# Attention of 32 heads: three more heads with one-copy gathering, V slices and one pair's projections moved, the centring of rows from ScalarE to VectorE

### What is the reference?

```python
h = _layernorm(x, ln1_g, ln1_b)
q, k, v = ((h @ w).reshape(B, S, 16, 64) for w in (sa_wq, sa_wk, sa_wv))
attn = softmax(einsum('bihd,bjhd->bhij', q, k) * 64 ** -0.5)
x = einsum('bhij,bjhd->bihd', attn, v).reshape(B, S, 1024) @ sa_wo + sa_bo + x
h = _layernorm(x, ln2_g, ln2_b)      # then cross-attention, ln3, feed-forward
```

### Which lines change?

Heads 0, 13 and 14 join PLAIN. The projections of pair 7 move from (11,7), (12,0), (12,7), (13,0) to (11,7), (12,0), (12,1), (12,7), both halves of k first, and GpSimd splits the weights of pair 8 in two heads instead of one. The V slices move one head earlier, except those of group 4 (the first of batch 1), which go two to a head into heads 14 and 15, and the first two of group 1, both in head 1; stores and loads of V move with them. The 16 row tiles that ScalarE centred in heads 12 and 29 are centred by VectorE.

```diff
...
 
-        PLAIN = (11, 12, 29, 30)
+        PLAIN = (0, 11, 12, 13, 14, 29, 30)
         STEPS = {5: 0, 6: 1, 7: 2}
...
         NQ = 4
-        BY_HALVES = (0, NP - 1, NP)
 
         def proj_of(g, n):
-            return ((("k", 0), ("q", 0), ("k", 1), ("q", 1)) if g in BY_HALVES else
+            return ((("k", 0), ("q", 0), ("k", 1), ("q", 1)) if g % NP == 0 else
                     (("k", 0), ("k", 1), ("q", 0), ("q", 1)))[n]
...
 
-        V_AT = {(0, 0): (0, 0, 1), (0, 1): (0, 1, 0), (0, 2): (0, 2, 3), (0, 3): (0, 3, 2)}
+        for n in range(NQ):
+            del PROJ_AT[2 * (NP - 3) + 1 + (n + 1) // 2, 7 * ((n + 1) % 2)]
+        for n, (at_tile, bank) in enumerate((((NH - 5, 7), 3), ((NH - 4, 0), 2), ((NH - 4, 1), 0), ((NH - 4, 7), 3))):
+            PROJ_AT[at_tile] = [(NP - 1, n, bank)]
+
+        V_AT = {(0, 0): (0, 0, 1), (0, 1): (0, 1, 0), (0, 2): (0, 2, 3), (0, 3): (0, 3, 2), (1, 1): (1, 0, 0), (1, 5): (1, 1, 3), (14, 1): (4, 0, 0), (14, 5): (4, 1, 3), (15, 1): (4, 2, 0), (15, 5): (4, 3, 3)}
         for u in range(1, US):
-            for i in range(4):
-                V_AT[4 * (u - 1) + i + 1, 1] = (u, i, 0)
+            if u != 4:
+                for i in range(4):
+                    if u > 1 or i > 1:
+                        V_AT[4 * (u - 1) + i, 1] = (u, i, 0)
 
...
 
-            at = [(0, t - 1)] if h == 0 and t < 5 else [(h, 1)] if t == 1 else []
+            at = [(0, t - 1)] if h == 0 and t < 5 else {1: [(h, 1)], 6: [(h, 5)]}.get(t, [])
             return [V_AT[a] for a in at if a in V_AT]
...
                 if p > 0:
-                    if (h - 1, 1) in V_AT:
-                        store_v(*V_AT[h - 1, 1][:2])
+                    for at in ((h - 1, 1), (h - 1, 5)):
+                        if at in V_AT:
+                            store_v(*V_AT[at][:2])
                     if p == NP - 1:
...
                         load_w(p + 2)
-                    if p % 2 and p // 2 + 2 < US:
-                        load_wv(p // 2 + 2)
-                    sp.wait_ge(s_op, 4 * (h - 1))
-                    load_wo(h)
-                    if (h, 1) in V_AT:
-                        store_v(*V_AT[h, 1][:2])
                     if p % 2 == 0:
                         stored(h // 4)
                         sp.wait_ge(s_pv, 8 * (h - 1))
                         load_v(h)
+                    elif p // 2 + 2 < US:
+                        load_wv(p // 2 + 2)
+                    sp.wait_ge(s_op, 4 * (h - 1))
+                    load_wo(h)
                     sp.wait_ge(s_pv, 8 * h)
                     load_v(h + 1)
                 if p == 1:
                     load_x(1)
+                for at in ((h, 1), (h, 5)):
+                    if at in V_AT and h > 0:
+                        store_v(*V_AT[at][:2])
                 if p == GS - 2:
...
                 g = h // 2 + 2
-                if g in (NP, NP + 1):
+                if g == NP + 1:
                     if h % 2:
                         split_w(g, 1)
                         split_w(g, 0)
                 elif g < GS:
                     split_w(g, 1 - h % 2)
-                if h % 4 == 0 and 0 < h < HS - 4:
-                    split_v(h // 4 + 1)
+                if h % 4 == 3 and h < HS - 8:
+                    split_v(h // 4 + 2)
                 if h > 0:
...
                             pe.wait_ge(a_op, 4 * (h - 2) + 3)
-                            if h == NH - 3:
-                                pe.wait_ge(d_hl, 6)
                         project_v(u, i, W[:, bank, :])
                     for g, n, bank in [] if t == 7 and early(h) else PROJ_AT.get((h, t), []):
-                        if (h, t) == (NH - 3, 0):
-                            pe.wait_ge(d_hl, 6)
+                        if t == 1:
+                            pe.wait_ge(a_op, 4 * (h - 2) + 3)
                         elif t == 0 and h == NH - 2:
...
                             if turns is TURN_X:
-                                pe.wait_ge(a_z, 4 + 4 * (c // 2))
+                                pe.wait_ge(d_z, 12 + 4 * (c // 2))
                                 turn_rows(W[:, bank, :], X[:, 1, :, :], c // 2, c % 2).then_inc(s_tr, 1)
...
 
-            def less_mean(to, b, t, signal):
-
-                n = NT * b + t
-                nc.scalar.activation(to, X[:, b, t, :], ACT.Identity, bias=mr[:, n:n + 1], scale=rs[:, n:n + 1]).then_inc(signal, 1)
-
             def centre(n):
...
                         gain(c // 2, c % 2, W[:, bank, :])
-
-                    if h == NH - 4 and t < 4:
-                        act.wait_ge(d_rs, 4)
-                        for i in (2 * t, 2 * t + 1):
-                            less_mean(X[:, 1, i, :], 1, i, a_z)
-                    if (h, t) == (HS - 3, 2):
-                        act.wait_ge(d_lr, 2)
-                        act.wait_ge(s_qkv, NQ * GS)
-                        act.wait_ge(p_wv, US)
-                    if h == HS - 3 and 2 <= t < 6:
-                        for i in (2 * t - 4, 2 * t - 3):
-                            less_mean(z0[:, i, :], 0, i, a_lz)
                     exp(h, t)
...
                         dve.wait_ge(d_rs, 3)
-                        V.scalar_tensor_tensor(mr[:, NT:2 * NT], mv[:, NT:2 * NT, 0], -1.0, rs[:, NT:2 * NT],
-                                               ALU.mult, ALU.mult).then_inc(d_rs, 1)
+                    if h == NH - 4 and t < 4:
+                        for i in (2 * t, 2 * t + 1):
+                            centre(X[:, 1, i, :], X[:, 1, i, :], NT + i, d_z)
                     if (h, t - 1) in TURN_X:
...
                         invert_sd(0)
+                    if (h, t) == (HS - 3, 2):
+                        dve.wait_ge(s_qkv, NQ * GS)
+                        dve.wait_ge(p_wv, US)
+                    if h == HS - 3 and 2 <= t < 6:
+                        for i in (2 * t - 4, 2 * t - 3):
+                            centre(z0[:, i, :], X[:, 0, i, :], i, d_lz)
                     if (h, t - 1) in TURN_Z:
                         c, bank = TURN_Z[h, t - 1]
                         split_z(c // 2, c % 2, W[:, bank, :])

...
```

More of the change, by code:

```diff
@@ L155, in build_block @@
         s_pre = sem("s_pre"); a_pre = sem("a_pre"); a_cnd = sem("a_cnd")
-        d_st = sem("d_st"); d_mv = sem("d_mv"); a_sd = sem("a_sd"); d_rs = sem("d_rs"); d_z = sem("d_z"); a_z = sem("a_z")
+        d_st = sem("d_st"); d_mv = sem("d_mv"); a_sd = sem("a_sd"); d_rs = sem("d_rs"); d_z = sem("d_z")
         s_tr = sem("s_tr"); a_h = sem("a_h"); a_hh = sem("a_hh"); d_hl = sem("d_hl")
@@ L265, in z_done @@
         def z_done(eng, n):
-            if n < 6:
-                eng.wait_ge(a_lz, 4 * n + 4)
+            if 2 <= n < 6:
+                eng.wait_ge(a_lz, 4 * n - 4)
             else:
-                eng.wait_ge(d_lz, 4 * n - 20)
+                eng.wait_ge(d_lz, 4 * n + 4 if n < 2 else 4 * n - 12)
         block = ctx.enter_context(nc.Block())
@@ L465, in split_w @@
                 pool.wait_ge(m_w[m], 16 * (g + 1))
-                if g - 1 in BY_HALVES:
+                if g % NP == 1:
                     pool.wait_ge(s_qkv, NQ * g - m)
@@ L612, in project @@
                 m = "qk".index(kind)
-                if n == 0 or proj_of(g, n - 1)[0] != kind and (n < 2 or g not in BY_HALVES):
+                if n == 0 or proj_of(g, n - 1)[0] != kind and (n < 2 or g % NP):
                     pe.wait_ge(p_w[m], g + 1)
@@ L834, in _ @@
                             pe.wait_ge(d_hl, 4 + 2 * (h - NH + 4) + 1)
+                        elif h > 0 and (h, 5) in V_AT:
+                            u, i, _ = V_AT[h, 5]
+                            pe.wait_ge(a_v, 4 * u + i + 1)
                         project(g, n, W[:, bank, :])
@@ L1014, in gain_x @@
                 if c in (4, 6):
-                    act.wait_ge(s_qkv, NQ * NP - 6 + c)
+                    act.wait_ge(s_qkv, NQ * NP - 3 + c // 2)
                 nc.scalar.copy(hT[0][:, k, by_col(n)], bank).then_inc(a_hh, 1)
@@ L1088, in centre @@
                     t = 4 * (n % 2) + i
-                    less_mean(z[:, t, :], b, t, a_lz)
+                    nc.scalar.activation(z[:, t, :], X[:, b, t, :], ACT.Identity, bias=mr[:, NT * b + t:NT * b + t + 1],
+                                         scale=rs[:, NT * b + t:NT * b + t + 1]).then_inc(a_lz, 1)
             def gate(F):
```

### What does the profiler show before the change?

The page is one execution under the profiler, slowest core; times in us unless marked ns, Lnnn a source line. Parts: engine busy times, 40 slices in busy tenths (PEclk is TensorE's granted clock), DMA queues, the critical chain, the costliest instruction groups (busy, mean ns, idle before and its releaser), DMA issues.

```text
span 1009.1 us, 29717 instructions
## 1 busy us (share of the span) xinstructions
PE 958.4 (95%) x12770; PEld 740.4 (73%) x12770; DVE 794.1 (79%) x900; ACT 651.6 (65%) x1199; POOL 435.7 (43%) x408
## 2 busy tenths in 40 slices
PE   7999999999999999999999999988999999999997
PEld 5667776766777766776676777665687989888887
DVE  4688888889988888888888889887959898454333
ACT  4767677777786777776777767886754454433322
POOL 5115554465544356755445654442442355700000
PEclk9999999999999999999999999999999999999999
DMA  8695466466354646635573664584110001100000
GB/s 185 177 190 144 107 119 135 81 142 144 68 135 84 163 91 143 131 71 127 103 155 74 125 148 85 106 215 80 49 44 1 1 21 44 43 1 21 22 22 22
DMA packets 178116, 96.29 MB, mean 95 GB/s; under 512 B 141120, under 2 KB 158016, under 8 KB 177600
## 3 DMA queue, kind: packets, MB, share of 16 engines
q1 hardware_dynamic: 177984, 94.38, 42.1%
HBM read 56.60 MB, written 12.58 MB: 69 GB/s over the span
## 4 chain that ended last, share of the span: by engine, by line
PE 47%; issue 23%; POOL 16%; ACT 9%; DVE 5%; ACTq 0%; POOLq 0%; DVEq 0%
PE W L682 12%; PE SC L762 8%; PE SC L653 6%; PE W L772 4%; POOL X L507 4%; POOL QKT L453 4%; PE W L940 3%; PE W L619 3%; ACT f_raw L1055 3%; PE SC L750 2%; PE W L629 2%; POOL OTF L495 2%; POOL QKT L450 2%; ACT PR L1026 2%; ACT OTF L1041 1%
## 5 line engine op out<-in xcount | busy, mean ns | idle before, releaser
L1026 ACT ACTIVATE PR<-SC,nmax 128x1024 f32<-128x1024 f32 x256 | 285.7, 1116 | 140.4 <-DVE nmax L1278 136.2
L1278 DVE TENSOR_REDUCE nmax<-SC 128x1 f32<-128x1024 f32 x256 | 304.5, 1206 | 80.9 <-PE SC L653 79.8
L1283 DVE STREAM_TRANSPOSE PR<-PR 128x1024 f32<-128x1024 f32 x256 | 314.1, 1234 | 13.6 <-ACT PR L1026 3.2
L682 PE MATMUL W<-PR,V 32*64 32x256 f32 x8192 | 241.0, 379 | 2.1 <-DVE QKT L1255 1.0
L653 PE MATMUL SC<-QKT 64*128 64x512 f32 x768 | 226.2, 418 | 6.5 <-ACT PR L1026 6.5
L653 PE MATMUL SC<-QKS 64*128 64x512 f32 x768 | 225.5, 417 | 5.7 <-ACT PR L1026 5.7
L682 PEld LDWEIGHTS W<-PR,V 32*64 32x64 f32 x8192 | 186.5, 132 | 51.2 <-issue 27.3
L507 POOL TENSOR_TENSOR X<-f_raw,X 128x512 f32<-128x512 f32 x128 | 161.4, 1288 | 145.0 <-ACT f_raw L1055 145.0
L653 PEld LDWEIGHTS SC<-QKT 64*128 64x128 f32 x768 | 131.1, 185 | 39.1 <-ACT PR L1026 18.1
L653 PEld LDWEIGHTS SC<-QKS 64*128 64x128 f32 x768 | 131.0, 185 | 38.3 <-ACT PR L1026 19.3
L495 POOL TENSOR_TENSOR OTF<-OTF 128x512 f32<-128x512 f32 x28 | 36.2, 1292 | 199.4 <-ACT OTF L1043 199.4
(11 more groups left out here) (139 smaller groups left out, 1614.6 us busy)
## 6 DMA issues: line engine op xcount, KB each, us to landing
V<-scratch_v SPq DMA_DIRECT2D x128, 256.0 KB, 5.0
QKS<-QKT SPq DMA_DIRECT2D x96, 256.0 KB, 4.0
scratch_v<-VST SPq DMA_DIRECT2D x32, 256.0 KB, 3.6
wo<-in_L_xattn_sa_wo_dram SPq DMA_DIRECT2D x64, 64.0 KB, 3.4
f_raw<-in_L_xattn_ff_w_dram SPq DMA_DIRECT2D x12, 256.0 KB, 3.0
X<-in_x_dram SPq DMA_DIRECT2D x4, 512.0 KB, 5.0
w_raw<-in_L_xattn_sa_wk_dram SPq DMA_DIRECT2D x16, 128.0 KB, 4.1
w_raw<-in_L_xattn_sa_wq_dram SPq DMA_DIRECT2D x16, 128.0 KB, 3.6
```

Source lines behind the costliest of these rows:

```text
L682: last = mm(W[cols, a, on:on + 2 * P], V4[s][rows, blk, :], PR[rows, NT * s:NT * s + NT, Q * blk:Q * blk + Q], start=(blk < 2), stop=(blk ...
L1026: nc.scalar.activation(PR[:, NT * s + t, :], SC[t % 2][:, :], ACT.Exp, bias=nmax[:, t % 4:t % 4 + 1], accum_out=den[:, s, t:t + 1]).then_i ...
L1278: V.tensor_reduce(nmax[:, t % 4:t % 4 + 1], SC[t % 2][:, :], AX, ALU.max, negate=True).then_inc(d_max, 1)
L1283: V.transpose(tile, tile).then_inc(d_tr, 1)
```

### How fast was the old version?

| | |
|---|---|
| time, median of 3 runs (lowest, highest) | 1010.22 us (1007.79, 1010.88) |
| the profiled execution: its own time, span | 1010.88 us, 1009.1 us |
| busy: PE, DVE, ACT, POOL | 958.4, 794.1, 651.6, 435.7 us |
| PE busy, DVE busy, ACT busy in 374 to 400 us | 24.59, 22.56, 19.68 us of 26 |
| PE busy and granted clock in 675 to 680 us | 2.98 us of 5, 0.77 |
| PE busy and granted clock in 685 to 690 us | 3.16 us of 5, 0.79 |
| one 128x256 tile centred: ScalarE (line 1080), VectorE (line 1248) | median 588 ns, 406 ns |

### What happened to the run time?

New time over old: 1.0121, so slower.

The change makes the kernel slower: 1021.87 us (median of 4 runs, 1019.88 to 1022.47) against 1009.23 us of the kernel before beside it. The ratio is 1.0121, with a 95% interval of 1.0098 to 1.0145. The profiled execution took 1022.12 us, with a span of 1020.2 us; that of before is 11.1 us shorter. The profiled execution of before (1010.88 us) was the slowest of its four, so the traces show 11.1 of the 12.6 us between the medians.

What follows compares the result with a forecast made beforehand. TensorE was taken to set the pace in the heads, busy 24.59 of 26 us. The terms 7 + 1 + 0.5 - 3 gave +5.5 us, so 1015.5 us, with a range of 1009.5 to 1019.5.

Steps and rivals of the forecast that it cites:

- the PLAIN term of the sum: Three heads made PLAIN: projection keeps TensorE busy 4.4 us instead of 2.0 each, three times 2.4, about +7 us.
- The way to a faster kernel: Extra PLAIN steps and V slices fill TensorE's gaps, costing 2 us; head 29 gives 5 or more: 1007 us. Faster by over 0.3%: 0.17.
- moved V slices would cost 1 us in all: V slices only move, but heads 13 and 28 give back less than heads 1, 14 and 15 pay: +1 us.
- VectorE's centring in head 12 would cost 0.5 us: Head 12: centring adds 8 x 0.406 = 3.2 us to VectorE, against 2.8 us of slack per head: +0.5 us.
- moved projections cost nothing: Projections were said only to move, like the V slices; the sum held no separate cost for them.
- head 29 would give back 3 us: Head 29, 24.63 us: ScalarE's eight centrings delay the exponentials; without them 2.5 to 3 us back, -3 in the sum.

### Why the forecast of a slower kernel was right, and too small

A stretch is here the time between ScalarE's gathering copies of two heads in turn, named by the later one: as the copy of head h starts in tile 5 of head h+1, stretch h runs from tile 5 of head h to tile 5 of head h+1. PLAIN heads are those with one-copy gathering, a V slice is a quarter of V of four heads, made in one tile, and (12,1) is tile 1 of head 12. A spell at half clock is a time of some 4 us in which TensorE's granted clock is 0.50.

**The main cause.** The change took the kernel from 1009.23 to 1021.87 us, 12.6 us where 5.5 were forecast. Longer projections and second V slices, both on the engine that sets the pace, caused it: with the three PLAIN heads and the moved V slices, and nothing else of the change, the kernel took 1022.59 us, as long as with all of it. Of 11.1 us of loss in the traces, 10.4 us lie in three stretches (1, 14 and 15), where both a longer projection of the head before and a second V slice fall on TensorE. With the three PLAIN heads alone each of these stretches went from 21.35 to 23.40 us, 6.15 us in all, and the kernel took 1015.18 us against 1008.76. With the V slices moved as well they went to 24.83 us, 4.3 us more. The remaining 0.6 us is what the stretch up to tile 5 of head 12 lost (3.1 us), less what those up to tile 5 of head 13 (1.8) and of head 30 (0.75) gave back, with 0.1 us elsewhere. That the kernel would be slower rested on the PLAIN term of the sum alone, and that term held; the terms of the V slices, of the centring and of head 29 all came out dearer than forecast. The way to a faster kernel, on which PLAIN steps and V slices fill gaps of TensorE and cost 2 us, falls by the 10.4 us.

**That PLAIN heads would cost 3 x 2.4 us.** Right in mechanism and nearly in size: 2.05 us each. The projection of such a head kept TensorE busy for 4.4 us instead of 2.0, because matmuls over 64 rows run in pairs beside each other and those over 128 rows one behind the other. The Trainium skill (TensorE: Matmul & The Clock Gate, Part 3: Packing small matmuls) says that matmuls over fewer rows can run concurrently in the array when placed apart; the 2.0 us for sixteen matmul records over 64 rows against 4.4 us for sixteen over 128 rows agree.

**That moved V slices would cost 1 us in all, since work only moves.** This step failed, and it is the largest miss: moving the slices took the kernel from 1015.18 to 1022.59 us, 7.4 us, of which the traces find 4.4 us in the stretches with a slice more or less. The forecast took the cost where a slice comes as nearly paid back where it goes. A slice at tile 5 of heads 1, 14 and 15, 1.7 us of matmuls, cost 1.43 us. A slice taken from tile 1 gave back 0.2 us in head 28, where TensorE then waited 1.35 us for the exponential; in head 13 it gave back 1.2 us. In head 12 taking it away cost 1.45 us (21.80 to 23.25): TensorE waited 1.84 us for the exponential in the empty slot, its granted clock fell from 1.00 to 0.50, and the next burst took 5.29 us instead of 3.71. So taking the slice away there was worth less than nothing. A second trace of the same kernel shows the same (1.83 us, half clock, 23.14 us). The Trainium skill (TensorE: Matmul & The Clock Gate, Part 1: The HAM clock gate) names two levels, 1.2 GHz for an idle array and 2.4 GHz for a busy one; windows of the trace that lie wholly in such a spell show 0.50, and those wholly outside 1.00, which agrees.

**That VectorE's centring in head 12 would cost 0.5 us, as VectorE has 2.8 us of slack per head.** This step failed. With the centring alone moved, the stretch took 23.90 us for 21.80, and the kernel 1011.75 us against 1008.76. The slack was an average over a head. Before the change VectorE had gaps of 0.28 and 0.82 us beside the first burst of head 12 and of 1.00 us behind the second, but none from the maximum of tile 0 (at 289.99 us) to that of tile 2 (at 294.59 us), and the centring was put into tiles 0 to 3. It was also longer than priced: 4.1 us for eight tiles, not 3.2. A pair of tiles took 1.12 and 1.57 us while GpSimd was at work, and 0.69 and 0.73 us where GpSimd was idle or ending its last split. The Trainium skill (SBUF — State Buffer, SBUF: two separate sides) says that a VectorE operation which reads one tensor through both of its ports and a GpSimd operation exclude each other; these durations fit that, though no run took GpSimd's work away. In the whole change the centring cannot be told from the noise: with it back on ScalarE the kernel took 1020.29 us, 1.0121 of before, the ratio of the whole change.

**That moved projections cost nothing.** This was put at nothing without a look at their buffers. The projection at (12,1) needed a third place in a staging buffer of two, and GpSimd, which frees it, was busy with 5.03 us of additions before it began on the first. ScalarE waited 1.69 us for GpSimd, TensorE 1.80, and the burst ran at half clock, 5.40 us. With the centring back on ScalarE this alone left the stretch at 23.18 us. With centring and projection together it is 24.92 us. Against that, head 13 lost a projection and a slice and got 1.8 us shorter. With the projections of pair 7 put back alone, the changed kernel did not get faster (1024.41 against 1021.87 us), so this move is not a cause of the loss as a whole.

**That head 29 would give back 3 us once ScalarE no longer centres.** This step failed: the stretch from tile 5 of head 29 to tile 5 of head 30 gave 0.75 us. It read the delay of the exponentials into the 24.63 us from 674.52 to 699.15 us, but six of the eight centrings had begun before that, from 666.4 us on, in a stretch of 21.23 us, no longer than an ordinary one. What stretched the next was the clock, which fell twice in it, and the clock did not depend on who centres. The stretches 28 and 29 together, over all traces:

| ScalarE or VectorE centres | spells at half clock | us |
|---|---|---|
| ScalarE, before | 2 | 45.86 |
| ScalarE, PLAIN heads alone | 2 | 45.76 |
| ScalarE, PLAIN heads and V slices, second trace | 2 | 45.74 |
| ScalarE, PLAIN heads and V slices, first trace | 1 | 44.24 |
| ScalarE, changed kernel with centring undone | 1 | 44.18 |
| VectorE, centring alone | 1 | 44.96 |
| VectorE, changed kernel | 1 | 45.21 |
| VectorE, changed kernel with pair 7 undone | 2 | 46.48 |

Each spell at half clock costs 1.3 to 1.7 us. At the same number of them, VectorE's centring is 0.6 to 1.0 us slower than ScalarE's, not faster. The 0.75 us came from one spell fewer, and as the same kernel showed one and two in two executions, nothing shows that the change brought it; it may be chance.

What stays open: single ordinary heads are 0.3 to 1.6 us longer, with a burst of matmuls interrupted while no semaphore holds it. In part this goes with the V slices: stretch 23 takes 22.4 to 22.9 us in all five traces of kernels with moved slices and 21.35 in the three without, while stretches 19 and 26 are 0.3 to 1.3 and 0.3 to 0.8 us longer in those three. Stretches 5 and 16 differ between two executions of one kernel. No run isolates the cause, and it may hold a part of the 7.4 us.

### What carries over to other kernels?

Where one engine is nearly full, work moved between its slots is not free: price the slot it comes to in full and the slot it leaves only by what the slowest chain there allows, and count with the chance that TensorE loses its clock behind the wait in the empty slot. Slack read as an average per head is worth nothing to work put into the tiles that have none: read the gaps tile by tile. When a third item enters a stage, look at how many buffers the stage has, who frees them and what else that engine has to do just then. Before a long head is put down to the work in it, place that work in the same stretch as the loss.

### What did the runs show of the hardware?

- A spell at a granted clock of 0.50, some 4 us long, made a burst of 3.71 us take 4.79 to 5.40 us. Each one looked at here began behind a wait of TensorE, but the length of the wait did not decide. In head 12, waits of 1.80, 1.84 and 1.29 us were followed by one, and waits of 1.47 us in two other kernels were not. In tile 1 of head 29 a wait of 1.29 us was followed by one in one execution and by none in another of the same kernel. Ahead of the projection of head 28, a wait of 2.02 us before the change was followed by one, and a wait of 2.12 us after it was not:

```profile
...
677.71 3.65 PE L709 MATMUL W<-wo,OTF 64*128 64x256 f32 x16 [2.02 <-POOL OTF L495]
...
```

```profile
...
689.57 2.00 PE L717 MATMUL W<-wo,OTF 64*128 64x256 f32 x16 [2.12 <-POOL OTF L503]
...
```

- One and the same kernel had one or two spells at half clock in heads 28 to 30 in two executions, 44.24 and 45.74 us. A difference of 1.5 us between two traces there is no evidence on the code.
- The centring of two tiles of 128x256 on VectorE took 0.69 us with GpSimd idle and up to 1.59 us with GpSimd at work, though the two engines read different tiles.
